# Vision tower with a class token on eight cores: another order of GpSimd's layer-norm roots, base additions and class-token steps, and a fused tail

## The diff under test

It does four things. GpSimd takes the roots of the last four slots in one step of its loop, ahead of the low part of slot 3, in three pieces. All eight base additions move behind that loop, and each waits for the comparison of one round of the router (a new semaphore, `s_asked`) where three waited for the sum of a round and five stood in the loop. The tail's multiplication and addition over 256 columns become four fused operations over 64 columns each per slot. The class token's projection steps move from steps 2, 4 and 5 of the strips to 7, 9 and 11, its later ones into the retention pipeline, with PSUM banks of their own; the centred weights are made at step 1 where it was step 2.

```diff
 def rooted_at(k):
-    return {5: range(0, 2), 7: range(2, 4), 9: range(4, 6), 10: range(6, 7), 11: range(7, 8)}.get(k, range(0))
+    return {5: [(0, 2)], 7: [(2, 4)], 9: [(4, 6), (6, 7), (7, 8)]}.get(k, [])
...
-        cls_bank = ps[:, 2, :]
+        cls_bank, cls_rest = ps[:, 3, :], ps[:, 4, 256:512]
...
-        CLS_STEPS = (2, 4, 5)
+        CLS_STEPS = (NG, NG + 2, NG + 4)
...
-        POOL_SCALES, BASES_FIRST = 5, 5
+        POOL_SCALES = 5
...
# GpSimd
-            cls_root(19)
-
             for k in range(STEPS):
...
-                if rooted_at(k):
-
-                    first, end = rooted_at(k)[0], rooted_at(k)[-1] + 1
+                if k == 1:
+                    cls_root(19)
+                for first, end in rooted_at(k):
+
                     cs, n = slice(PER * first, PER * end), end - first
                     pool.wait_ge(n2["stats"], end)
...
                     pool.wait_ge(n2["high"], s + 1)
                     nc.gpsimd.tensor_tensor(xparts[:, slot(s), 1, :], xn[:, slot(s), :], xparts[:, slot(s), 0, :],
                                             ALU.subtract).then_inc(n2["parts"], 1)
-                    if s >= BASES_FIRST:
-                        continue
-                    nc.gpsimd.tensor_tensor(base[:, slot(s), :], X[:, slot(s), :], xn[:, slot(s), :], ALU.add).then_inc(s_base, 1)
-
-            for s in range(BASES_FIRST, NSLOT):
-                pool.wait_ge(s_cmp, s - BASES_FIRST + 1)
+
+            for s in range(NSLOT):
+                pool.wait_ge(s_asked, s + 1)
+                pool.wait_ge(n2["normed"], s + 1)
                 nc.gpsimd.tensor_tensor(base[:, slot(s), :], X[:, slot(s), :], xn[:, slot(s), :], ALU.add).then_inc(s_base, 1)
# ScalarE
-                if k == 1:
+                if k == 4:
 
                     act.wait_ge(s_setup, 24)
+                    act.wait_ge(s_state, 2 * k + 1)
...
# VectorE, strips
-                if k == 2:
+                if k == 1:
                     dve.wait_ge(s_wmean, 1)
...
-            cls_norm(14, ch2, cxn2)
-            cls_scale(14, cxn2)
...
# VectorE, retention
-                if k in (0, 2):
-                    class_token(3 + k)
+                if k == 0:
+                    class_token(2)
+                if k == 1:
+                    cls_norm(14, ch2, cxn2)
+                if k == 2:
+                    cls_scale(14, cxn2)
                 if 0 <= k - 2 < NSLOT:
                     mask_scores(k - 2)
+                if k == 3:
+                    class_token(3)
+                if k == 4:
+                    setup(24)
+                if k == 5:
+                    class_token(5)
...
# VectorE, ask(n)
-                    link(nc.vector.tensor_tensor(reached, v, b, ALU.is_ge))
+                    nc.vector.tensor_tensor(reached, v, b, ALU.is_ge).then_inc(s_asked, 1)
                 else:
-                    link(nc.vector.scalar_tensor_tensor(reached, v, found[:, n, 0:1], b, ALU.subtract, ALU.is_ge))
+                    nc.vector.scalar_tensor_tensor(reached, v, found[:, n, 0:1], b, ALU.subtract, ALU.is_ge).then_inc(s_asked, 1)
+                dve.wait_ge(s_asked, n + 1)
...
# VectorE, tail
-            for t in range(NSLOT + 1):
-                if t < NSLOT:
-                    dve.wait_ge(s_yev, t + 1)
-                    nc.vector.tensor_tensor(yraw[:, slot(t), :], yraw[:, slot(t), :],
-                                            wsel[:, 1 + PER * t:1 + PER * t + PER].unsqueeze(2).broadcast_to([128, PER, D]),
-                                            ALU.mult).then_inc(s_mul, 1)
-                if t:
-                    dve.wait_ge(s_mul, t)
-                    dve.wait_ge(s_base, t)
-                    nc.vector.tensor_tensor(yraw[:, slot(t - 1), :], yraw[:, slot(t - 1), :], base[:, slot(t - 1), :],
-                                            ALU.add).then_inc(s_fin, 1)
-                if t == 1:
+            for t in range(NSLOT):
+                dve.wait_ge(s_yev, t + 1)
+                dve.wait_ge(s_base, t + 1)
+                for n in range(PER * t, PER * t + PER):
+                    last = nc.vector.scalar_tensor_tensor(yraw[:, n, :], yraw[:, n, :], wsel[:, 1 + n:2 + n],
+                                                          base[:, n, :], ALU.mult, ALU.add)
+                last.then_inc(s_fin, 1)
+                if t == 0:
                     nc.vector.scalar_tensor_tensor(czz, cy, wsel[0:1, 0:1], cbase, ALU.mult, ALU.add).then_inc(s_cls, 1)
# TensorE
...
                 if step == 0:
                     pe.wait_ge(s_wproj, 1)
                     pe.wait_ge(s_setup, 7)
+                    pe.wait_ge(s_strd, NG - 1)
...
-                    if g == 1:
-
-                        pe.wait_ge(s_setup, 14)
...
             def keys_values(t):
...
+                if t == 4:
+                    pe.wait_ge(s_setup, 25)
...
             def from_state(t):
                 pe.wait_ge(s_state, 2 * t + 3)
-                if t == 0:
-                    pe.wait_ge(s_setup, 27)
...
-                if k < 3:
-                    class_token(3 + k)
+                if 3 <= k < 6:
+                    class_token(k)
```

More of the change, by code:

```diff
@@ L348, in vit_tower @@
         s_wrc, s_negated = sem("centred_router_weights_step"), sem("mean_negated")
+        s_asked = sem("thresholds_compared")
         s_cmp, s_cnt, s_chain = sem("count_asked"), sem("count_done"), sem("router_step")
         s_hid, s_gelu, s_y, s_yev = sem("hidden_done"), sem("gelu_done"), sem("ffn_done"), sem("ffn_read")
-        s_mul, s_fin, s_cls = sem("ffn_weighted"), sem("result_ready"), sem("cls_result_ready")
+        s_fin, s_cls = sem("result_ready"), sem("cls_result_ready")
         N_STRIPS = 16 * 2 * NG
-        CLS_STEPS = (2, 4, 5)
+        CLS_STEPS = (NG, NG + 2, NG + 4)
         TURN_LAG = 5
@@ L568, in _ @@
                                          pt, ACT.Copy).then_inc(s_qkt, 1)
-                if k == 1:
+                if k == 4:
                     act.wait_ge(s_setup, 24)
+                    act.wait_ge(s_state, 2 * k + 1)
                     for h in range(NH):
-                        last = nc.scalar.activation(ccol[:, 2 + h:3 + h], cls_bank[:, 4 + h:5 + h],
+                        last = nc.scalar.activation(ccol[:, 2 + h:3 + h], cls_rest[:, 4 + h:5 + h],
                                                     ACT.Gelu_apprx_tanh, bias=b1t[:, h:h + 1])
@@ L675, in class_token @@
                     setup(8)
-                    nc.vector.tensor_copy(ccol[0:64, 0:1], pa[0:64, 0, 0:1]).then_inc(s_setup, 1)
+                    nc.vector.tensor_copy(ccol[0:64, 0:1], cls_bank[0:64, 0:1]).then_inc(s_setup, 1)
                 if step == 1:
@@ L679, in class_token @@
                     nc.vector.tensor_copy(cqkv.rearrange("p (a e j) -> p e a j", a=3, e=2),
-                                          pa[0:1, 0, 0:192].rearrange("p (e a j) -> p e a j", a=3, e=2)).then_inc(s_setup, 1)
+                                          cls_bank[0:1, 0:192].rearrange("p (e a j) -> p e a j", a=3, e=2)).then_inc(s_setup, 1)
                     setup(11)
@@ L686, in class_token @@
                     setup(13)
-                    nc.vector.tensor_scalar(P[:, PRING - 1, :], pa[:, 0, 256:320], GAMMA ** -256.0, None, ALU.mult).then_inc(s_state, 1)
+                    nc.vector.tensor_scalar(P[:, PRING - 1, :], cls_bank[:, 256:320], GAMMA ** -256.0, None, ALU.mult).then_inc(s_state, 1)
                     nc.vector.scalar_tensor_tensor(ch2, cv, cst1[:, 4:5], crow, ALU.mult, ALU.add).then_inc(s_setup, 1)
@@ L690, in class_token @@
                     setup(22)
-                    nc.vector.tensor_copy(ccol[0:64, 1:2], cls_bank[0:64, 0:1])
+                    nc.vector.tensor_copy(ccol[0:64, 1:2], cls_rest[0:64, 0:1])
                     nc.vector.tensor_tensor(cbase, ch2, cxn2, ALU.add).then_inc(s_setup, 1)
@@ L694, in class_token @@
                     setup(26)
-                    nc.vector.tensor_tensor(cy, cls_bank[0:1, 64:128], b2t[0:1, :], ALU.add)
+                    nc.vector.tensor_tensor(cy, cls_rest[0:1, 64:128], b2t[0:1, :], ALU.add)
                     nc.vector.scalar_tensor_tensor(ctmp, cxn2, 1.0, wrt[0:1, :], ALU.mult, ALU.mult,
@@ L974, in class_token @@
                     pe.wait_ge(s_setup, 7)
-                    nc.tensor.transpose(pa[0:64, 0, 0:1], cxn, const("ident", 1)[:, 0:1]).then_inc(s_setup, 1)
+                    pe.wait_ge(s_strd, NG - 1)
+                    nc.tensor.transpose(cls_bank[0:64, 0:1], cxn, const("ident", 1)[:, 0:1]).then_inc(s_setup, 1)
                 if step == 1:
                     pe.wait_ge(s_setup, 9)
-                    mm(pa[0:1, 0, 0:192], ccol[0:64, 0:1], wall[0:64, PROJ:PROJ + 3 * D],
+                    mm(cls_bank[0:1, 0:192], ccol[0:64, 0:1], wall[0:64, PROJ:PROJ + 3 * D],
                        start=True, stop=True).then_inc(s_setup, 1)
@@ L982, in class_token @@
                     for u in range(2):
```

(8 more changed lines are left out.)

## What the kernel has to compute

```python
h = involution_tokens(x)                      # 4096 tokens of 64
h = concat([cls_tok, h], axis=1)              # 4097 tokens
h = h + retention(layernorm(h))               # Q, K with xPos, ret = Q K^T * gamma^(n-m), ret V
z = layernorm(h)
weights = (z @ wr + br)[..., 0]               # the router
_, idx = top_k(weights, int(0.5 * 4097))
sel_idx = idx[:, :k - 1]
y = gelu(z[sel_idx] @ w1 + b1) @ w2 + b2
out = z
out[sel_idx] = y * weights[sel_idx]
out = out + z
h = h + out
```

## Where the time went without the edit

| | before |
|---|---|
| time, median of 3 runs | 125.86 us (125.23 to 126.05) |
| the profiled execution's own time | 125.95 us |
| its span (core 3, the slowest; cores 120.6 to 124.2) | 124.2 us |
| TensorE busy with matmuls | 94.5 us (76%) |
| VectorE busy | 86.2 us (69%) |
| ScalarE busy | 60.7 us (49%) |
| GpSimd busy | 52.6 us (42%) |
| chain that ended last: GpSimd, VectorE, TensorE | 14%, 11%, 11% |
| in it: line 484 (power), 494 (base), 490 (low parts), all GpSimd | 4%, 3%, 3% |
| line 494, five base additions on GpSimd | 3.6 us, 724 ns each |

### Its profile

How to read it: one execution, slowest core, us unless ns; L and a number is a source line. 1 busy time by engine, 2 the same in 40 slices (tenths; PEclk the granted TensorE clock), 3 DMA queues, 4 the chain that set the end, 5 groups by cost and what they waited for, 6 DMA issues and landing times. The chain is left out here.

```text
span 124.2 us, 3489 instructions; the slowest of 8 cores (120.6 to 124.2 us)
## 1 busy us (share of the span) xinstructions
PE 94.5 (76%) x1317; PEld 67.4 (54%) x1317; DVE 86.2 (69%) x355; ACT 60.7 (49%) x136; POOL 52.6 (42%) x88
## 2 busy tenths in 40 slices
PE   3909998965597949999999998987735996999000
PEld 1203567843465638878888887844423563667000
DVE  3040536978967686238999999987059589977991
ACT  4007885356478212132022168799971997663000
POOL 1010771997691144043144869889960217000000
PEclk9995999999855595589999999999997699999965
DMA  3999952214114810000000000000000000000086
GB/s 81 134 225 250 428 224 58 73 42 101 33 42 108 190 45 5 0 0 5 0 8 0 8 0 0 5 8 0 0 0 0 5 0 0 5 0 0 0 182 156
DMA packets 10417, 7.52 MB, mean 61 GB/s; under 512 B 8738, under 2 KB 9634, under 8 KB 10146
## 3 DMA queue, kind: packets, MB, share of 16 engines
q1 hardware_dynamic: 10256, 6.94, 21.6%
q10 hardware_dynamic: 146, 0.37, 1.3%
HBM read 5.21 MB, written 2.10 MB: 59 GB/s over the span
## 5 line engine op out<-in xcount | busy, mean ns | idle before, releaser
L561 ACT ACTIVATE V<-pa 128x256 f32<-128x256 f32 x8 | 3.1, 384 | 24.3 <-DVE terms L762 24.3
L473 POOL TENSOR_TENSOR qk<-terms 128x256 f32<-128x256 f32 x8 | 5.9, 732 | 18.9 <-DVE terms L762 18.8
L1084 PE MATMUL pa<-wall,xT 128*128 128x192 bf16 x96 | 11.1, 276 | 1.8 <-ACT V L561 1.8
L762 DVE TENSOR_TENSOR terms<-pa,trig 128x512 f32<-128x512 f32 x16 | 10.3, 684 | 3.1 <-PE pa L1084 3.1
L579 ACT ACTIVATE xn<-X,st 128x64 f32<-128x64 f32 x32 | 11.4, 432 | 1.1 <-POOL st L487 1.1
L1165 PE MATMUL banks<-xT,wall 128*128 128x512 f16 x36 | 10.3, 419 | 1.6 <-ACT xT L594 1.6
L1084 PEld LDWEIGHTS pa<-wall,xT 128*128 128x128 f16 x96 | 9.1, 110 | 3.0 <-DVE terms L762 1.8
L1181 PE MATMUL banks<-late,hid 128*64 128x64 f32 x256 | 10.3, 232 | 0.0
L490 POOL TENSOR_TENSOR xparts<-xn,xparts 128x256 f16<-128x256 f32 x8 | 5.4, 674 | 11.3 <-ACT xparts L583 11.3
L957 PE MATMUL banks<-ones_b 128*128 128x512 bf16 x17 | 8.2, 632 | 2.2 <-DVE units L617 2.2
L1181 PEld LDWEIGHTS banks<-late,hid 128*64 128x64 f32 x256 | 8.7, 143 | 1.3 <-issue 0.9
(11 more groups left out here) (168 smaller groups left out, 225.3 us busy)
## 6 DMA issues: line engine op xcount, KB each, us to landing
trig<-in_position_tables_dram SPq DMA_DIRECT2D x2, 1024.0 KB, 12.5
X<-h_scratch SPq DMA_DIRECT2D x4, 256.0 KB, 5.1
out_dram<-hnorm SPq DMA_DIRECT2D x8, 128.0 KB
h_scratch<-hrow SPq DMA_DIRECT2D x12, 80.0 KB, 2.2
late<-in_late_dram SPq DMA_DIRECT2D x1, 601.5 KB, 10.3
xin<-in_x_dram SPq DMA_DIRECT2D x2, 272.0 KB, 8.1
xin<-in_x_dram SPq DMA_DIRECT2D x2, 256.0 KB, 8.3
early<-in_early_dram ACTq DMA_DIRECT2D x1, 361.5 KB, 6.0
```

The lines of the kernel that those rows point to most:

```text
L762: nc.vector.tensor_tensor(terms[:, 2 * ring:2 * ring + 2, :].rearrange("p t (g n) -> p t g n", g=4)[:, :, 2 * u:2 * u + 2, :], src.unsquee ...
L1084: last = mm(projected[:, 2 * u:2 * u + 2, :, c, :], xT[:, 128 * n:128 * n + 128], wall3[:, i, PROJ:PROJ + 3 * D].rearrange("p (e a j) -> p ...
```

## Measured

Run time went down by 2.8%.

| | before | after |
|---|---|---|
| time, median | 125.95 us (125.23 to 126.59, 4 runs) | 121.21 us (120.90 to 121.91, 4 runs) |
| ratio of the runs, 95% interval | | 0.9716 (0.9661 to 0.9770) |
| span of the slowest core | 124.2 us (core 3) | 119.0 us (core 1) |
| cores of the profiled execution | 120.6 to 124.2 us | 117.4 to 119.0 us |

The account below looks back on a forecast made before the run. Where the change acts, GpSimd's chain of roots, low parts and base additions (71 to 91 us) was taken to set the end; 3.5 + 0.3 + 1.0 - 0.3 + 0.9 = 5.4 us, from 125.9 to 120.5 us, range 118.3 to 122.8 us.

Parts of the forecast that it names:

- The last root earlier, the first count 3.5 us earlier: GpSimd's chain ahead of the router: last root near 87.5 us, first count near 91 us, 3.5 us gained.
- The clock regained, 0.3 us: TensorE behind the first count: the clock regained gives only about 0.3 us, as ScalarE is busy nearly without a break.
- The strips, 1.0 us: In the strips TensorE no longer waits for the class token, 1.54 and 1.44 us, part of it slack: 1.0 us gained.
- The moved class steps cost 0.3 us in retention: The class token's steps moved into the retention pipeline, which VectorE paces, cost 0.3 us there.
- The tail, 0.9 us gained by four fused operations 0.15 us apart: In the tail, four fused operations take 0.56 us a slot against 0.67 us for two: eight slots save 0.9 us.
- The way to the other side that was named: Starved transposes, lower clock and class steps delaying strips and retention eat all the gain: 127.5 us; slower given 0.03.

## Review

### Why the prediction was right in the total, and wrong in two terms

The main cause of the measured outcome is GpSimd's chain ahead of the router: of the 4.23 us that the stages' medians sum to, 2.93 us lie between the last statistics and the first count. With GpSimd's order of before put back alone, the kernel took 125.39 us instead of 121.21 us, and the ratio to the kernel before was 0.9992. That run overstates the chain somewhat, as 1.35 us of its loss come behind the first count, at a lower clock for longer than in the kernel before. 120.5 us was predicted, in a range of 118.3 to 122.8 us, and 121.21 us was measured.

- **The last root earlier, the first count 3.5 us earlier.** Right in kind, and 0.6 us too large: between the last statistics and the first count the kernel after takes 2.93 us less. From the last slot's statistics step to the last router weights it took 5.66 us before and 2.32 us after. With the roots alone put back behind the low parts it took 3.62 us, so the additions out of the loop give 2.04 us and the order 1.30 us; the split was not predicted. TensorE's wait at the first count fell from 3.57 to 0.98 us, not to nothing: the low parts of two slots, pushed behind the roots, run for 1.30 us beside the router's first operations, one of which takes 0.59 us instead of 0.18 us. That took 0.41 us back. The Trainium skill, "SBUF — State Buffer", "Who interferes with whom", says that VectorE and GpSimd share a pair of ports, that a VectorE instruction in a two-port mode, which `tensor_scalar` can enter, contends for it, and that whichever issues first holds the pair for its whole instruction while the other is blocked. The trace agrees for this `tensor_scalar`: the 0.59 us operation ends at 86.73 us, GpSimd's at 86.70 us.
- **The clock regained, 0.3 us.** Right: from the first count to the end of the weights 21.37 us became 21.07 us, and the six products behind the count 1.47 us, at a granted clock of 1.00, instead of 2.64 us at 0.54 (the prediction read 0.50). But the term is small only against the kernel before. With GpSimd's order put back into the changed kernel, five of the eight cores needed 22.4 to 22.6 us for that stretch: after a wait of 3.56 us TensorE ran at a granted clock of 0.50, and six products took 2.74 us instead of 1.47 us.
- **The strips, 1.0 us.** Right in kind, and too small: rotation 0, VectorE's first product with the position tables and the start of retention, began 2.0 us earlier than before and 1.3 us earlier than with the class token's steps put back. Those two kernels do the same work in the strips, and their medians lie 0.7 us apart (43.45 and 42.77 us), so this stage is known to no better than that.
- **The moved class steps cost 0.3 us in retention.** This step failed, in both halves of retention. From rotation 3 to rotation 7 (VectorE's products with the position tables in slots 3 and 7) the kernel after takes 1.97 us longer; without the class token's last steps 1.80 us of it go. Their own length makes less than half of it: VectorE, which paces this stretch, is busy for 17.52 us of it instead of 16.33 us, and idle for 1.47 us instead of 0.70 us. 0.47 us of the busy time is one fused operation on 64 numbers that takes 0.67 us beside GpSimd where it took 0.20 us; most of the idle time is VectorE's waits of 0.70, 0.31 and 0.17 us for TensorE's products around these steps, some of which it had before in another place. Timeline after:

```profile
54.65 0.15 DVE L690 COPY ccol<-banks 64x1 f32<-64x1 f32 x1 [0.70 <-PE banks L992]
...
59.36 0.61 DVE L780 SCALAR_TENSOR_TENSOR P<-P,banks 128x128 f32<-128x128 f32 x2 [0.31 <-PE banks L996]
...
63.86 0.73 POOL L473 TENSOR_TENSOR qk<-terms 128x256 f32<-128x256 f32 x1
63.86 0.21 DVE L694 TENSOR_TENSOR cl<-banks,late 1x64 f32<-1x64 f32 x1 [0.17 <-PE banks L1002]
64.00 0.67 DVE L695 SCALAR_TENSOR_TENSOR cl<-cl,late 1x64 f32<-1x64 f32 x1
```

  and the same operation before:

```profile
55.36 0.20 DVE L696 SCALAR_TENSOR_TENSOR cl<-cl,late 1x64 f32<-1x64 f32 x1
```

  What hid this in the total is a gain that the prediction did not have: from rotation 0 to 3, where the same steps used to stand, 11.44 us became 9.58 us. With the class token put back it is 11.39 us again, and the slowest core shows twelve products at 2.10 us that take 1.15 us at full clock. How the median's 1.86 us divide between the steps themselves and the clock was not taken apart. The move as a whole is worth having: with it undone the kernel took 123.52 us, 2.3 us more by the medians, and 1.2 us more by the stages.
- **The tail, 0.9 us gained by four fused operations 0.15 us apart.** This step failed in sign: the tail went from 5.67 to 6.56 us. With the old tail put back alone the kernel took 120.46 us, 0.75 us less than with the new one. The spacing of 0.15 us was read from the router's products, which have the same shape but a constant as their scalar. The tail's operations read one weight per partition, and come 0.196 us apart. With a constant in its place they took 207 ns each instead of 268 ns, and the tail 4.63 us, close to the 4.5 us reckoned for it (8 x 0.56). The Trainium skill, "Vector Engine (DVE) Microarchitecture Reference", "Measured stream behaviour on trn2", gives, for built-in operations with one or two sources, about 75 ns per instruction and 1.04 ns per column. By it 64 columns make an estimated 142 ns, and the 256 columns of the old tail 342 ns; the trace agrees with both where the scalar is a constant or none is read (0.135 us with the constant, 0.34 us in the old tail), and not with the weight per partition (0.196 us).

That the total came out near is luck, as the missed terms nearly cancel: the tail 1.8 us worse than forecast (+0.89 against -0.9), the strips 1.0 us and the start of retention 1.86 us better, the rest of retention 1.67 us worse, GpSimd's chain 0.57 us worse; from -5.4 us that makes the -4.23 us of the stages. The way to the other side that was named, starved transposes and moved steps that eat the gain, did not come: from 84 us on, where the low parts come later, none of TensorE's transposes of them has a wait ahead of it in the timeline of any core, and the moved steps are a net gain.

### What to carry to other kernels

Follow the one operation that the next stage waits for back through its engine, and take everything off that engine's queue in front of it that has a later use; here a small addition of 0.72 us, five times, of which two stood behind the last statistics, cost 2.0 us of the stage ahead of the router. The shorter wait also kept TensorE from the lower clock: behind 0.98 us of it (the changed kernel) and 1.86 us (the roots alone put back) the granted clock was 1.00, behind 3.56 us (GpSimd's whole order put back) it fell to 0.50. Take the spacing of an operation only from rows with the same kind of scalar, not only the same shape. Small steps of a side chain cost their length on the engine that paces the stretch and what that engine waits for at their place, so compare places and not lengths alone.

### What the runs showed that was not expected

- A fused operation over 64 columns costs 61 ns more with a scalar per partition than with a constant (268 against 207 ns, 32 of each). So over the eight slots two operations of 256 columns each (5.67 us) beat four fused ones of 64 (6.56 us).
- The same wait of 3.56 us at the first count cost nothing on one core and 1.5 us on others: from there to the end of the weights the cores of one execution took 21.07 to 22.59 us, while in the changed kernel, where the wait is 0.98 us, all eight took 21.04 to 21.10 us.
- Beside a GpSimd operation, VectorE operations of 0.18 and 0.20 us took 0.59 and 0.67 us, over three times their length.
